# Second attention of a two-layer block: K's parts stacked in 128 rows, V as weights in two strips, probabilities normalised by POOL

## The chip, the cores and the metric

The kernel runs on one core of one Trainium2 chip. The metric is the device time of one execution in microseconds (us). Engines: PE is TensorE (PEld its weight loads), DVE is VectorE, ACT is ScalarE, POOL is GpSimd; SP's queue issues DMAs.

## The reference, cut to what matters

Two layers, each a cross-attention and a feed-forward network, over x of 32 batches x 100 tokens x 256; only the second attention is touched:

```
x = x + attention0(layernorm(x), ctx);  x = x + ffn0(layernorm(x))
q = (layernorm(x) @ Wq) * 64**-0.5      # 8 heads of 64
k, v = ctx @ Wk, ctx @ Wv               # ctx: 32 x 361 x 256
out = softmax(q k^T) v                  # per batch and head: 100 x 361 scores
x = x + out @ Wo + bo
x = x + ffn1(layernorm(x))              # 32 experts and a shared one
```

All arithmetic is fp32. An fp32r matmul is one pass over rounded operands; to keep precision a value is split into a high part and a low part, and a product of two split operands is taken as high x high + high x low + low x high (`split_product`, L56).

## The kernel before, in words

`program` (L2184) runs the stages one after another; `queries_block` writes the second layer's queries to `q_t` (4 chunks of 128 rows, two heads to a chunk), then `attention_block` (L710) runs with `lvl = 1`. Its loop goes over the 32 batches, and in a batch over the 8 heads; each engine's program is written out by hand, and semaphores join them. A pair of batches is the body of a hardware loop (`peeled`, L44).

In step h of batch b, PE does in this order: the scores of head h (`ps_s`, 100 x 362, three fp32r products: q high x k high, q high x k low, q low x k high); three transposes of the probabilities of two heads ago into `ps_p`; the product of the probabilities of four heads ago with V (`ps_o`, three fp32 products, probabilities as weights, V of 64 columns moving; an fp32 product is two matmul instructions); and a side task from `tasks` (L744): K of the next batch in steps 0, 1, 2, 4 (six fp32r products each), transposes of the output rows (OT) in step 5, V of the next batch in 5, 6, 7, the output projection (OP) in 7.

The heads of a chunk share 128 rows, so K is used whole, and the queries are spread: `spread_q` (POOL, L908 to L923) multiplies each chunk by a 0/1 mask `hmask` into `qm`, ACT casts that to the high part, and POOL subtracts to get the low part. DVE takes the row maximum (`neg_max`, L1006), ACT the exponential with its row sum (L1121), DVE copies transposed probabilities (`prob_t`, L1014), and once per batch DVE takes the reciprocal of the sums (L1019) and scales the output rows by it (`o_row`, L1026), which PE transposes and multiplies by Wo. ACT and DVE evacuate K as high and low part (`kt_s`, L1072 and L990), DVE evacuates V (L978). ACT and POOL split the context (L1080, L928).

Of the kernel before, what the change touches and what calls it, by code (L numbers as in the profile page):

```python
# [21 lines left out]
ds = bass.ds  # L22
# [687 lines left out]
def attention_block(nc, lvl, x, q_t, ident, heads, ctx_dram, wk_dram, wv_dram, wo_dram, bk_dram, bv_dram,  # L710
                    bo_dram, hmask_dram, q_dram, k_dram, stats):

    dk = D // heads if lvl == 0 else 64
    H = heads
    nch = H * dk // P
    HPC = P // dk
    TRANSPOSE_LAG, PV_LAG = 2, 4


    stack = 3 * dk <= P // 2


    VN = max(dk, 32)
    K_AHEAD = 2 if stack else 1
    CTX_STEP = 5 if stack else heads - 3
    K_STEPS = (8, 9, 11, 13)
    K_PIECES = len(K_STEPS)
    Q_PARTS, K_PARTS = (0, 1, 0), (0, 0, 1)
    if lvl == 0:
        tasks = [(3, "V", 0, 0), (5, "OT", 0, 0), (6, "OP", 0, 0), (8, "V", 1, 0), (10, "V", 2, 0), (12, "K", 0, 0),
                 (14, "K", 1, 0)]  # L740
        EVAC_LAG, X_BANKS = 1, 1
        s_bank = [h % 3 for h in range(H - 1)] + [1]
    else:
        tasks = [(0, "K", 0, 0), (1, "K", 1, 1), (2, "K", 2, 0), (4, "K", 3, 1), (5, "OT", 0, 0), (5, "V", 0, 1),  # L744
                 (6, "V", 1, 0), (7, "V", 2, 1), (7, "OP", 0, 0)]
        EVAC_LAG, X_BANKS = 0, 2
        s_bank = [h % 2 for h in range(H)]
    OT_STEP = next(s for s, k, _, _ in tasks if k == "OT")
    OP_STEP = next(s for s, k, _, _ in tasks if k == "OP")

    with ExitStack() as ctx:
        m = Memory(nc, ctx, f"a{lvl}")
        w_raw = m.sb("w_raw", [P, DC, nch * P])
        wk_s = [m.sb(f"wk_s{j}", [P, DC, nch * P], F32R) for j in range(2)]
        wv_s = [m.sb(f"wv_s{j}", [P, DC, nch * P], F32R) for j in range(2)]
        wo = m.sb("wo", [P, nch, D])
        bk = m.sb("bk", [P, nch])
        bv = m.sb("bv", [P, nch * P]) if bv_dram is not None else None
        bo = m.sb("bo", [S, D])
        QPC = hmask_dram.shape[1]  # L760
        hmask = m.sb("hmask", [P, QPC])
        ctx_t = [m.sb(f"ctx{j}", [P, DC, NKP]) for j in range(2)]
        ctx_s = [[m.sb(f"ctx{j}_s{i}", [P, DC, NKP], F32R) for i in range(2)] for j in range(2)]
        v = [m.sb(f"v{j}", [P, KC, nch * P]) for j in range(2)]
# [12 lines left out]
        row_inv = m.sb("row_inv", [S, H])
        prob = [m.sb(f"prob{j}", [S, NKP]) for j in range(4)]
        prob_t = [m.sb(f"prob_t{j}", [P, KC * S]) for j in range(4)]
        o_row = m.sb("o_row", [S, nch * P])  # L780
        o_t = m.sb("o_t", [P, nch, S])
        ps_s = [m.ps(f"ps_s{j}") for j in range(max(s_bank) + 1)]
        ps_p = [m.ps(f"ps_p{j}") for j in range(2)]
        ps_o = [m.ps(f"ps_o{j}") for j in range(2)]
        ps_x = [m.ps(f"ps_x{j}") for j in range(X_BANKS)]
        unused = ("qm_done", "q_hi") if stack else ("q_loaded", "k_stored", "k_loaded", "ks_ready")
        (loaded, cleared, w_loaded, w_ready, ctx_hi, ctx_ready, q_loaded, qm_done, q_hi, q_ready, k_done, k_hi,
         k_ready, k_stored, k_loaded, ks_ready, v_done, v_ready, xb_ready, scores_done, max_ready, prob_ready,
         pt_done, pt_ready, pv_done, inv_ready, o_ready, ot_done, ot_ready, out_done, x_ready) = (
            None if n in unused else m.sem(n) for n in  # L790
            ("loaded", "cleared", "w_loaded", "w_ready", "ctx_hi", "ctx_ready", "q_loaded", "qm_done", "q_hi",
             "q_ready", "k_done", "k_hi", "k_ready", "k_stored", "k_loaded", "ks_ready", "v_done", "v_ready",
             "xb_ready", "scores_done", "max_ready", "prob_ready", "pt_done", "pt_ready", "pv_done", "inv_ready",
             "o_ready", "ot_done", "ot_ready", "out_done", "x_ready"))
        ctx_loaded = [m.sem(f"ctx_loaded{j}") for j in range(2)]
        loads = [(wo, wo_dram), (hmask, hmask_dram)]
        if bk_dram is not None:
            loads += [(bk, bk_dram), (bv, bv_dram.partition_broadcast(P))]
        loads.append((bo, bo_dram.partition_broadcast(S)))
        LOADED = 16 * len(loads)  # L800
        CLEARED = 8 if stack else 6
        STACKED = 16 * 6

        def has_prev(b):
            return not (isinstance(b, int) and b == 0)

        def has_cur(b):
            return not (isinstance(b, int) and b >= NB)

        def has_next(b):  # L810
            return not (isinstance(b, int) and b >= NB - 1)

        def has_next2(b):
            return not (isinstance(b, int) and b >= NB - 2)

        def has_k(b):

            return has_next2(b) if K_AHEAD == 2 else has_next(b)

        def lagged(b, h, lag):  # L820

            if h >= lag:
                return b, h - lag, has_cur(b)
            return b - 1, H + h - lag, has_prev(b)

        def head_outputs(p):

            a = ps_o[p][0:S, 0:H * VN]
            return bass.AP(a.tensor, a.offset, [list(a.ap[0]), [VN // dk * VN, H * dk // VN], [VN + dk, VN // dk],
                                                [1, dk]])  # L830

        def load_ctx(engine, b, p):
            engine.dma_start(ctx_t[p][:, :, 0:NK],
                             ctx_dram[ds(b, 1)].rearrange("o p c s -> p (o c) s")).then_inc(ctx_loaded[p], 16)

        block = ctx.enter_context(nc.Block())

        @block.sync
        def _(sp):
            sp.dma_start(w_raw[:, :, :], wk_dram).then_inc(w_loaded, 16)  # L840
            if not stack:
                load_ctx(sp, 0, 0)
            for dst, src in loads:
                sp.dma_start(dst[tuple(slice(None) for _ in dst.shape)], src).then_inc(loaded, 16)
            if not stack:
                load_ctx(sp, 1, 1)
            sp.wait_ge(w_ready, 2)
            sp.dma_start(w_raw[:, :, :], wv_dram).then_inc(w_loaded, 16)

            def stacked(dram, j):  # L850

                return dram.rearrange("(pair j d) t -> j d pair t", j=2, d=dk)[j]

            def load_q(b):
                if not isinstance(b, int) or b >= 1:
                    sp.wait_ge(q_ready, b)
                for j in range(2):
                    for r, part in enumerate(Q_PARTS):
                        o = P // 2 * j + dk * r
                        sp.dma_start(q_raw[o:o + dk, :, :],  # L860
                                     stacked(q_dram[part], j)[:, :, ds(b * S, S)]).then_inc(q_loaded, 16)

            def stack_k(b):

                sp.wait_ge(k_ready, b * nch + nch)
                for part in range(2):
                    if part and (not isinstance(b, int) or b >= 1):
                        sp.wait_ge(ks_ready, b * K_PIECES)
                    sp.dma_start(k_dram[part].rearrange("(c p) n -> p c n", p=P),
                                 kt[0][part][:, :, :].bitcast(F32)).then_inc(k_stored, 16)  # L870
                sp.wait_ge(k_stored, b * 32 + 32)
                for j in range(2):
                    for r, part in enumerate(K_PARTS):
                        o = P // 2 * j + dk * r
                        sp.dma_start(k_raw[o:o + dk, :, :], stacked(k_dram[part], j)).then_inc(k_loaded, 16)

            if stack:
                sp.wait_ge(cleared, CLEARED)
                load_q(0)
# [1391 lines left out]
```

## Time and profile before

| | |
|---|---|
| median of 3 runs (lowest to highest) | 2848.62 us (2842.1 to 2849.4) |
| profiled execution: its time, its span | 2847.57 us, 2845.9 us |
| mean granted TensorE clock | 0.924 |
| busy over the span: PE, DVE, ACT, POOL | 86%, 59%, 39%, 39% |

The span runs from the first to the last instruction. The second attention has its first instruction at 1179 us and its last at 1869 us. Busy shares are unions: instructions of one engine that overlap in the record count once. A timeline row gives a start, a length and what ran; with "x6" it is six instructions merged, and the start of the next row on the same engine tells how fast the engine went through them better than the length, since the length holds the last one's way through the array.

### The profile page before, as it was taken

The numbers are of one execution on the slowest core, as the hardware profiler recorded it, in microseconds if no ns is written. First come the engines' busy times: TensorE is split into PE (matmuls) and PEld (weight loads), VectorE is DVE, ScalarE is ACT, GpSimd is POOL, SyncE is SP. The second block draws the span as 40 slices with busy tenths as digits, with TensorE's granted clock in tenths as the row PEclk, the third lists the DMA queues.
The fourth block names the chain that finished last, engine by engine and source line by source line (L and its number), as shares of the span: only waits on it lengthen the run. The fifth ranks groups of instructions, "written<-read, shape, count | busy, mean of one in ns | idle before, by whom it ended". The sixth has DMA issues, their size and how long they took to land. (4 is left out here: it accounts for less than half of the span.)

```text
span 2845.9 us, 53551 instructions
## 1 busy us (share of the span) xinstructions
PE 2455.9 (86%) x18413; PEld 2209.9 (78%) x18413; DVE 1670.9 (59%) x3587; ACT 1099.7 (39%) x2245; POOL 1122.3 (39%) x1060
## 2 busy tenths in 40 slices
PE   4399999995288872699999999935999999999999
PEld 2278888874288871499999999935999999999998
DVE  6477777767266655355555555535555555555555
ACT  1155555553266630144444444312333333333333
POOL 2444444534566653223232332202333333333333
PEclk9599999995699985899999999966999999999999
DMA  3355455523355531100000000030000000000001
GB/s 108 109 115 120 109 118 117 119 63 124 120 191 182 178 112 46 45 17 21 16 21 16 16 21 16 6 94 17 18 17 11 17 17 17 11 17 17 12 16 47
DMA packets 105005, 174.11 MB, mean 61 GB/s; under 512 B 21876, under 2 KB 86204, under 8 KB 99260
## 3 DMA queue, kind: packets, MB, share of 16 engines
q1 hardware_dynamic: 85372, 136.70, 16.8%
q0 software_dynamic: 19520, 35.91, 4.5%
q8 instruction: 70, 1.15, 0.2%
q14 instruction: 43, 0.35, 0.0%
HBM read 109.76 MB, written 26.87 MB: 48 GB/s over the span
## 5 line engine op out<-in xcount | busy, mean ns | idle before, releaser
L2083 POOL TENSOR_TENSOR e_hid_s<-e_hid,e_hid_s 128x512 fp32r<-128x512 f32 (+1 forms) x231 | 271.7, 1176 | 536.8 <-ACT e_hid_s L2143 535.9
L2112 DVE TENSOR_TENSOR e_hid<-e_sg,e_ps_u 128x512 f32<-128x512 f32 (+1 forms) x231 | 145.6, 630 | 385.2 <-ACT e_sg L2136 318.5
L61 PE MATMUL e_ps_g<-all_x_s,e_w_s 128*128 128x512 f32 (+1 forms) x1386 | 325.5, 370 | 31.2 <-POOL e_w_s L2075 31.2
L2096 DVE SCALAR_TENSOR_TENSOR all_acc<-e_ps_d,e_wt,all_acc 128x256 f32<-128x256 f32 x825 | 343.0, 475 | 1.2 <-PE e_ps_d L61 1.2
L61 PEld LDWEIGHTS e_ps_d<-e_w_s,e_hid_s 128*128 128x128 f32 x2475 | 325.2, 190 | 12.3 <-POOL e_hid_s L2083 2.0
L61 PE MATMUL e_ps_d<-e_w_s,e_hid_s 128*128 128x256 f32 x2475 | 332.6, 282 | 1.4 <-POOL e_hid_s L2083 1.4
L61 PE MATMUL e_ps_u<-all_x_s,e_w_s 128*128 128x512 f32 (+1 forms) x1386 | 320.0, 366 | 0.0
L436 DVE TENSOR_REDUCE a_neg_max<-a_ps_e 100x1 f32<-100x361 f32 x512 | 248.1, 526 | 70.5 <-PE a_ps_e L619 69.6
L61 PEld LDWEIGHTS e_ps_g<-all_x_s,e_w_s 128*128 128x128 f32 x1386 | 240.9, 190 | 54.7 <-POOL e_w_s L2075 31.3
L61 PEld LDWEIGHTS e_ps_u<-all_x_s,e_w_s 128*128 128x128 f32 x1386 | 253.4, 188 | 31.7
L1121 ACT ACTIVATE a_prob<-a_ps_s,a_neg_max 100x361 f32<-100x361 f32 x256 | 144.7, 565 | 337.7 <-DVE a_neg_max L1006 337.7
L61 PE MATMUL a_ps_x<-a_ctx_s,a_wk_s 128*128 128x362 f32 x1152 | 242.1, 347 | 26.0 <-POOL a_wv_s L938 19.6
L2143 ACT CAST e_hid_s<-e_hid 128x512 fp32r<-128x512 f32 (+1 forms) x231 | 132.9, 575 | 340.4 <-DVE e_hid L2112 227.7
L61 PE MATMUL a_ps_x<-a_wv_s,a_ctx_s 128*128 128x512 f32 (+2 forms) x1152 | 245.6, 349 | 7.6 <-DVE a_o_row L465 6.5
L922 POOL TENSOR_TENSOR a_qs_s<-a_qm,a_qs_s 128x800 fp32r<-128x800 f32 x32 | 61.3, 1917 | 420.4 <-ACT a_qs_s L1085 420.4
L61 PEld LDWEIGHTS a_ps_x<-a_ctx_s,a_wk_s 128*128 128x128 f32 x1152 | 192.9, 195 | 38.6 <-issue 20.2
L2136 ACT ACTIVATE e_sg<-e_ps_g 128x512 f32<-128x512 f32 (+1 forms) x231 | 127.7, 553 | 241.4 <-PE e_ps_g L61 239.5
L61 PEld LDWEIGHTS a_ps_x<-a_wv_s,a_ctx_s 128*128 128x128 f32 (+1 forms) x1152 | 179.8, 187 | 33.0 <-DVE a_o_row L465 13.8
L521 ACT ACTIVATE a_prob_t<-a_ps_g 128x600 f32<-128x600 f32 x256 | 170.4, 666 | 48.7 <-PE a_ps_g L609 48.7
L1338 POOL TENSOR_TENSOR w_w_s<-w_w,w_w_s 128x1024 fp32r<-128x1024 f32 x74 | 175.0, 2402 | 23.5 <-ACT w_w_s L1332 23.1
L61 PE MATMUL a_ps_s<-a_kt_s,a_qs_s 128*100 128x362 f32 x768 | 177.1, 338 | 0.5 <-ACT a_prob L1121 0.5
L1252 PE MATMUL a_ps_o<-a_v,a_prob_t 128*100 128x64 f32 x1536 | 169.5, 247 | 0.0
(209 smaller groups left out, 4448.0 us busy)
## 6 DMA issues: line engine op xcount, KB each, us to landing
w_w<-in_w SPq DMA_DIRECT2D x40, 1024.0 KB, 6.8
a_ks<-a_kt_s SPq DMA_DIRECT2D x256, 90.2 KB, 3.0
e_w<-in_we SPq DMA_DIRECT2D x33, 384.0 KB, 3.0
a_ctx<-in_ctx POOLq DMA_DIRECT2D x32, 361.0 KB, 3.6
a_ks<-a_kt_s POOLq DMA_DIRECT2D x128, 90.2 KB, 2.9
a_ctx<-in_ctx SPq DMA_DIRECT2D x32, 361.0 KB, 3.4
a_qs<-q_parts SPq DMA_DIRECT2D x96, 100.0 KB, 4.1
q_parts<-q_q_s SPq DMA_DIRECT2D x16, 400.0 KB, 2.5
```

What stands on the lines that cost most here:

```text
L61: ins = nc.tensor.matmul(out, x, y, start=first and n == 0, stop=last and n == len(parts) - 1)
L436: nc.vector.tensor_reduce(neg_max[:, b % 2, h:h + 1], ps_e[n % 2][0:S, 0:NK], AX.X, ALU.max, negate=True).then_inc(max_ready, 1)
L521: nc.scalar.activation(prob_t[n % 4][:, :], ps_g[n % 2][:, G_AT:G_AT + GW], ACT.Exp).then_inc(p_ready, 1)
L922: nc.gpsimd.tensor_tensor(qs[p][1][:, :, :], qm[:, :, :], qs[p][0][:, :, :].bitcast(F32), ALU.subtract).then_inc(q_ready, 1)
L1121: nc.scalar.activation(prob[h % 4][:, 0:NK], ps_s[s_bank[h]][0:S, 0:NK], ACT.Exp, bias=neg_max[:, p, h:h + 1], accum_out=row_sum[:, p, h:h ...
L1252: ins = nc.tensor.matmul(ps_o[pv][0:S, hv * VN:(hv + 1) * VN], prob_t[hv % 4][:, kc * S:(kc + 1) * S], v[pv][:, kc, f:f + VN], start=(kc = ...
L1338: tensor_tensor(low, w, high.bitcast(F32), ALU.subtract).then_inc(self.w_low, 1)
L2083: nc.gpsimd.tensor_tensor(hid_s[q][1][:, 0:cols], hid[q][:, 0:cols], hid_s[q][0][:, 0:cols].bitcast(F32), ALU.subtract).then_inc(hid_low, 1)
L2096: nc.vector.scalar_tensor_tensor(acc[:, t, :], ps_d[k][:, 0:D], wt[p][:, t:t + 1], acc[:, t, :], ALU.mult, ALU.add).then_inc(acc_ready, 1)
L2112: nc.vector.tensor_tensor(hid[q][:, 0:cols], sg[q][:, 0:cols], ps_u[q][:, 0:cols], ALU.mult).then_inc(hid_ready, 1)
L2136: nc.scalar.activation(sg[q][:, 0:cols], ps_g[q][:, 0:cols], ACT.Silu).then_inc(s_ready, 1)
L2143: nc.scalar.copy(hid_s[q][0][:, 0:cols], hid[q][:, 0:cols]).then_inc(hid_high, 1)
```

## The change

`attention1_block` takes the place of `attention_block`; the loops are written out over all batches. K's high part of one head takes 64 rows and its low part the other 64, so one product with q (high part in both halves) gives q high x k high + q high x k low, and a second one with q's low part (zero in the other half) the third term. ACT writes K's high part twice, DVE its low part to `kl`, and SP's queue moves that to the other 64 rows by SBUF to SBUF DMAs. The queries' high part comes from ACT, for the swapped half after a DMA. DVE takes a reciprocal per head, POOL scales the probabilities by it before they are transposed. V is the weight operand (64 columns), the transposed probabilities move (100 columns); two heads write to the two 64-row halves of `ps_v`, which is the transposed output already. `hmask` goes.

```diff
-def attention_block(nc, lvl, x, q_t, ident, heads, ctx_dram, ...):
+def attention1_block(nc, x, q_t, ident, ctx_dram, wk_dram, wv_dram, wo_dram, bo_dram):
+    T_LAG, PV_LAG = 3, 5
...
+        # SP
+            def swap_q(b):
+                if b >= 2:
+                    sp.wait_ge(q_high, 4 * (b - 1))
+                sp.dma_start(q_sw[b % 2][64:128, :, :], q_t[0:64, :, at]).then_inc(q_swapped[b % 2], 16)
+                sp.dma_start(q_sw[b % 2][0:64, :, :], q_t[64:128, :, at]).then_inc(q_swapped[b % 2], 16)
+            def stack_k(b, c):
+                sp.wait_ge(k_low, NCH * b + c + 1)
+                sp.dma_start(ks[b % 2][64:128, c, 0, :].bitcast(F32), kl[0:64, c, :].bitcast(F32)
+                sp.dma_start(ks[b % 2][0:64, c, 1, :].bitcast(F32), kl[64:128, c, :].bitcast(F32)
...
+            for b in range(-1, NB):
+                if exists(b + 1):
+                    swap_q(b + 1)
+                if exists(b + 3) and b + 3 >= 2:
+                    sp.wait_ge(ctx_low, b + 2)
+                    load_ctx(b + 3)
+                for c in range(NCH):
+                    if exists(b + 1):
+                        stack_k(b + 1, c)
...
+        # POOL
+            def normalise(n):
+                pool.wait_ge(inv_ready, n + 1)
+                nc.gpsimd.tensor_scalar(prob[n % 6][:, 0:NK], prob[n % 6][:, 0:NK], row_inv[:, b % 2, h:h + 1], None,
+                                        ALU.mult).then_inc(n_ready, 1)
...
+                    if head_exists(n - 1):
+                        normalise(n - 1)
+                    if h == 1 and exists(b + 1):
+                        split_q(b + 1)
+                    if h == 3 and exists(b - 1):
+                        add_bo(b - 1)
+                    if h == 5 and exists(b + 2):
+                        split_ctx(b + 2)
...
+        # DVE
+                    if head_exists(n):
+                        reduce(n)
+                    if h == 0 and exists(b):
+                        evacuate_v(b, 2)
+                    if 1 <= h <= NCH and exists(b + 1):
+                        k_lower(b + 1, h - 1)
+                    if head_exists(n - 1):
+                        invert(n - 1)
+                    if head_exists(n - T_LAG):
+                        copy_transposed(n - T_LAG)
+                    if h == 5 and exists(b - 1):
+                        add_out(b - 1)
+                    if h >= 6 and exists(b + 1):
+                        evacuate_v(b + 1, h - 6)
...
+        # ACT
+                nc.scalar.copy(ks[b % 2][:, c, :, :], ps_x[c % 2][:, 0:NKE].unsqueeze(1).to_broadcast([P, 2, NKE])
+                               ).then_inc(k_high, 1)
...
+            split_w(wk_s, wk_loaded)
+            act.wait_ge(cleared, CLEARED)
...
+                    if 1 <= h <= NCH and exists(b + 1):
+                        k_upper(b + 1, h - 1)
+                    if head_exists(n):
+                        probs(n)
+                    if h == 0 and exists(b + 1):
+                        own_q(b + 1)
+                    if h == 3 and exists(b - 1):
+                        copy_out(b - 1)
+                    if h == 4 and exists(b + 2):
+                        split_ctx(b + 2)
+                    if h in (5, 6) and exists(b + 1):
+                        swapped_q(b + 1, h - 5)
...
+        # PE
+                if h == 0:
+                    pe.wait_ge(k_stacked[b % 2], STACKED * (b // 2 + 1))
+                    pe.wait_ge(q_low, 2 * b + 2)
+                    pe.wait_ge(q_high, 4 * b + 4)
+                if n >= 3:
+                    pe.wait_ge(p_ready, n - 2)
+                for i, q in enumerate((qh, ql)):
+                    ins = nc.tensor.matmul(ps_s[n % 3][0:S, 0:NKE], q[b % 2][:, h, :], ks[b % 2][:, h // 2, h % 2, :],
...
+                pe.wait_ge(t_ready, n + 2)
+                for kc in range(KC):
+                    rows = min(P, NK - kc * P)
+                    for j in two:
+                        ins = nc.tensor.matmul(ps_v[64 * j:64 * j + DK, p * S:(p + 1) * S],
+                                               v[b % 2][0:rows, kc, (2 * p + j) * DK:(2 * p + j + 1) * DK],
+                                               prob_t[(n + j) % 4][0:rows, kc * S:(kc + 1) * S],
...
+                    if head_exists(n):
+                        scores(n)
+                    if head_exists(n - T_LAG):
+                        transpose(n - T_LAG)
+                    if h % 2 == 1 and head_exists(n - PV_LAG):
+                        weighted(n - PV_LAG)
+                    if h < NCH and exists(b + 1):
+                        project_k(b + 1, h)
+                    if h == 4 and exists(b - 1):
+                        project_out(b - 1)
+                    if h >= 5 and exists(b + 1):
+                        project_v(b + 1, h - 5)
```

## Rows read from the trace of the kernel before

**Rows 1.** Windows: stretch, us, busy of PE, PEld, DVE, ACT, POOL; PEclk, DMA, GB/s.
```profile
1500.00:1600.00 100.00, 100.00 (x724) 92.60 (x723) 57.94 (x126) 43.63 (x112) 31.99 (x35) 1.00 0.07 18
```

**Rows 2.** Timeline of PE, parts of one batch.
```profile
1507.73 0.51 PE L1203 MATMUL a_ps_x<-all_ident,a_o_row 100*128 100x100 f32 x4
1508.02 1.64 PE L61 MATMUL a_ps_x<-a_wv_s,a_ctx_s 128*128 128x512 f32 x6
1509.50 0.66 PE L61 MATMUL a_ps_s<-a_kt_s,a_qs_s 128*100 128x362 f32 x3
1510.00 0.42 PE L1239 MATMUL a_ps_p<-all_ident,a_prob 100*128 100x100 f32 x3
1510.25 0.66 PE L1252 MATMUL a_ps_o<-a_v,a_prob_t 128*100 128x64 f32 x6
1510.73 1.65 PE L61 MATMUL a_ps_x<-a_wv_s,a_ctx_s 128*128 128x512 f32 x6
...
1514.92 1.89 PE L1209 MATMUL a_ps_x<-a_wo,a_o_t 128*100 128x256 f32 x8
1516.46 0.85 PE L61 MATMUL a_ps_s<-a_kt_s,a_qs_s 128*100 128x362 f32 x3
...
1517.87 1.24 PE L61 MATMUL a_ps_x<-a_ctx_s,a_wk_s 128*128 128x362 f32 x6
1518.95 0.66 PE L61 MATMUL a_ps_s<-a_kt_s,a_qs_s 128*100 128x362 f32 x3
```

**Rows 3.** Timeline of the first attention, where V lies in four strips.
```profile
403.28 0.50 PEld L632 LDWEIGHTS a_ps_v<-a_prob_t,a_v 128*32 128x32 f32 x24
403.28 0.72 PE L632 MATMUL a_ps_v<-a_prob_t,a_v 128*32 128x100 f32 x24
...
403.93 0.25 PEld L619 LDWEIGHTS a_ps_e<-a_ks,a_qs 96*100 96x100 f32 x2 [0.15 <-issue]
```

**Rows 4.** Lines by form, 1220 to 1830 us: busy, mean ns | idle before, releasers.
```profile
L61 PE MATMUL a_ps_s<-a_kt_s,a_qs_s 128*100 128x362 f32 x708 | 163.1, 338 | 0.0
...
L1121 ACT ACTIVATE a_prob<-a_ps_s,a_neg_max 100x361 f32<-100x361 f32 x236 | 133.4, 565 | 314.0 <-DVE a_neg_max L1006 314.0
L1006 DVE TENSOR_REDUCE a_neg_max<-a_ps_s 100x1 f32<-100x361 f32 x236 | 124.1, 526 | 1.7
...
L1014 DVE COPY a_prob_t<-a_ps_p 128x300 f32<-128x300 f32 x236 | 108.5, 460 | 0.0
...
L990 DVE TENSOR_TENSOR a_kt_s<-a_ps_x,a_kt_s 128x362 fp32r<-128x362 f32 x117 | 62.5, 535 | 113.9 <-ACT a_kt_s L1072 113.9
...
L916 POOL TENSOR_TENSOR a_qm<-l_q_t,a_hmask 128x200 f32<-128x200 f32 x120 | 58.8, 522 | 17.1 <-PE a_ps_s L61 17.1
L922 POOL TENSOR_TENSOR a_qs_s<-a_qm,a_qs_s 128x800 fp32r<-128x800 f32 x30 | 57.5, 1918 | 405.7 <-ACT a_qs_s L1085 405.7
...
L1072 ACT CAST a_kt_s<-a_ps_x 128x362 fp32r<-128x362 f32 x117 | 54.1, 462 | 32.4 <-PE a_ps_x L61 28.3
...
L1019 DVE RECIPROCAL a_row_inv<-a_row_sum 100x8 f32<-100x8 f32 x29 | 5.6, 193 | 0.0
```

**Rows 5.** Lines by form of POOL over the whole span (last stage).
```profile
L2083 POOL TENSOR_TENSOR e_hid_s<-e_hid,e_hid_s 128x384 fp32r<-128x384 f32 x99 | 100.7, 1017 | 158.4 <-ACT e_hid_s L2143 157.5
```

**Rows 6.** Page, part 6: DMA issues, KB each, median us from issue to landing.
```profile
a_ks<-a_kt_s SPq DMA_DIRECT2D x256, 90.2 KB, 3.0
```

**Rows 7.** Timeline, beginning and end of the second attention.
```profile
1178.94 0.34 SPq L840 DMA_DIRECT2D a_w_raw<-in_wk  x1
...
1186.87 1.04 ACT L1090 CAST a_wk_s<-a_w_raw 128x1024 fp32r<-128x1024 f32 x1 [14.50 <-DMA a_bo<-in_bo]
...
1210.11 0.66 PE L61 MATMUL a_ps_s<-a_kt_s,a_qs_s 128*100 128x362 f32 x3
...
1847.50 0.85 PE L61 MATMUL a_ps_s<-a_kt_s,a_qs_s 128*100 128x362 f32 x3
...
1868.36 0.42 DVE L1046 TENSOR_TENSOR all_x<-a_ps_x,all_x 100x256 f32<-100x256 f32 x1 [4.84 <-PE a_ps_x L1209]
```

More of the change, by code:

```diff
@@ L795, in attention_block @@
[L795 to L808, printed above, removed]
@@ L841, in _ @@
[L841 to L861, printed above, removed]
@@ L863, in stack_k @@
[L863 to L875, printed above, removed]
@@ new lines, in split_q @@
+            def split_q(b):
+                at = slice(b * S, (b + 1) * S)
+                pool.wait_ge(q_high, 4 * b + 2)
+                if b >= 2:
+                    pool.wait_ge(s_done, (b - 1) * H)
+                for j in two:
+                    rows = slice(64 * j, 64 * j + 64)
+                    nc.gpsimd.tensor_tensor(halves(ql[b % 2])[rows, :, j, :], q_t[rows, :, at],
+                                            halves(qh[b % 2])[rows, :, j, :].bitcast(F32), ALU.subtract).then_inc(q_low, 1)
+                    pool.wait_ge(q_low, 2 * b + j + 1)
@@ L957, in _ @@
-            peeled(nc.gpsimd, NB, batch)
+            pool.wait_ge(loaded, 32)
+            for b in range(-1, NB + 1):
+                for h in range(H):
+                    n = b * H + h
+                    if head_exists(n - 1):
[6 more added lines that the diff above has]
+                        split_ctx(b + 2)
@@ L1052, in batch, with reduce @@
[L1052 to L1057 removed]
+            def reduce(n):
+                b, h = n // H, n % H
+                dve.wait_ge(s_done, n + 1)
+                nc.vector.tensor_reduce(neg_max[:, b % 2, h:h + 1], ps_s[n % 3][0:S, 0:NK], AX.X, ALU.max,
+                                        negate=True).then_inc(max_ready, 1)
@@ L1091, in _ @@
-            split_w(wk_s, 0)
-            split_ctx(0, 0, 0)
-            split_w(wv_s, 1)
-            if not stack:
-                split_q(0, 0)
-            split_ctx(1, 0, 1)
-            for c in range(nch):
-                evac_k(0, 0, c)
-            def copy_stacked_k(b, p, piece):
-                if piece == 0:
-                    act.wait_ge(k_loaded, b * STACKED + STACKED)
-                    if not isinstance(b, int) or b >= 2:
-                        act.wait_ge(scores_done, (b - 1) * H)
-                pairs = slice(piece * H // 2 // K_PIECES, (piece + 1) * H // 2 // K_PIECES)
-                nc.scalar.copy(ks[p][:, pairs, :], k_raw[:, pairs, :]).then_inc(ks_ready, 1)
@@ L1142, in batch, with split_w, split_ctx @@
-            def batch(b, half, p):
-                for h in range(H):
-                    step(b, half, p, h)
-            peeled(nc.scalar, NB, batch)
-            for h in range(OT_STEP + 1):
-                step(NB, NB // 2, 0, h)
+            def split_w(w_s, sem):
+                act.wait_ge(sem, 16)
+                nc.scalar.copy(w_s[0][:, :, :], w_raw[:, :, :]).then_inc(w_high, 1)
+            def split_ctx(b):
+                act.wait_ge(ctx_loaded[b % 2], 16 * (b // 2 + 1))
+                if b >= 2:
+                    act.wait_ge(v_done, KC * (b - 1))
+                nc.scalar.copy(ctx_s[b % 2][0][:, :, :], ctx_t[b % 2][:, :, :]).then_inc(ctx_high, 1)
@@ new lines, in k_upper, with own_q @@
+            def k_upper(b, c):
+                act.wait_ge(k_done, NCH * b + c + 1)
+                if b >= 2 and c == 0:
+                    act.wait_ge(s_done, (b - 1) * H)
+                nc.scalar.copy(ks[b % 2][:, c, :, :], ps_x[c % 2][:, 0:NKE].unsqueeze(1).to_broadcast([P, 2, NKE])
+                               ).then_inc(k_high, 1)
+            def own_q(b):
+                at = slice(b * S, (b + 1) * S)
+                if b >= 2:
+                    act.wait_ge(s_done, (b - 1) * H)
+                for j in two:
+                    rows = slice(64 * j, 64 * j + 64)
+                    nc.scalar.copy(halves(qh[b % 2])[rows, :, j, :], q_t[rows, :, at]).then_inc(q_high, 1)
@@ new lines, in swapped_q, with copy_out @@
+            def swapped_q(b, j):
+                act.wait_ge(q_swapped[b % 2], 32 * (b // 2 + 1))
+                rows = slice(64 - 64 * j, 128 - 64 * j)
+                nc.scalar.copy(halves(qh[b % 2])[rows, :, j, :], q_sw[b % 2][rows, :, :]).then_inc(q_high, 1)
+            def copy_out(b):
+                act.wait_ge(pv_done, 4 * b + 4)
+                if b >= 1:
+                    act.wait_ge(out_done, b)
+                nc.scalar.copy(o_t[:, :, :].rearrange("p c s -> p (c s)"), ps_v[:, 0:NCH * S]).then_inc(o_ready, 1)
@@ L1177, in project_k, with project_out @@
                 ins.then_inc(k_done, 1)
-            def project_v(p, kc, bank):
+            def project_out(b):
+                pe.wait_ge(o_ready, b + 1)
+                if exists(b + 2):
+                    pe.wait_ge(k_low, NCH * (b + 2) + 3)
+                for c in range(NCH):
+                    ins = nc.tensor.matmul(ps_x[0][0:S, 0:D], o_t[:, c, :], wo[:, c, :], start=(c == 0),
+                                           stop=(c == NCH - 1))
+                ins.then_inc(out_done, 1)
```

564 lines of the change are left out of this document (157 added, 407 removed).

## The prediction

> **What bounds the kernel now.** I read the windows first, because the shares of the page average stages with different limits. In a stretch in the middle of the second attention PE is busy 100.00 of 100 us at PEclk 1.00, which is the 2.4 GHz level, while DVE has 58, ACT 44 and POOL 32 [rows 1]. So there PE is the bound, and a microsecond off PE's own work is a microsecond off the time as long as PE keeps its supply. Second, the lines by form: the long idle times stand with ACT waiting for the maximum and POOL waiting for ACT [rows 4], and PE's groups show 0.0. Those waits are the slack of engines that are not the bound. Third, PE's timeline of one batch, which gives the price of each piece as the distance from its start to the next start [rows 2]; the lengths there overlap and can't be added. Last, the whole loop: the first scores of batch 0 start at 1210.11 and those of batch 31 at 1847.50 [rows 7], 637.4 us for 31 batches, 20.56 each.
>
> **PE, part by part.** A batch holds 8 heads.
>
> Scores: three products take 0.50 (1509.50 to 1510.00) [rows 2]. One product lasts 0.338 [rows 4] and three together 0.66, so they follow each other at (0.66 - 0.338) / 2 = 0.16. The change leaves two: 0.16 less a head, 1.3 a batch. Bounds: if the next weight load lies open behind a run of two, only 0.08 goes, 0.65 a batch; all three products can't go, so 1.3 is also nearly the most.
>
> V: a head now takes 0.48 (1510.25 to 1510.73), a pair 0.96, for 12 instructions with 100 columns of weights. Two strips of 64 columns do not occur in the trace. The nearest row is the first attention, which has four strips of 32, the same 100 moving columns and the same 12 x 64 = 24 x 32 = 768 columns of weights: its 24 instructions start at 403.28 and the next product's weights at 403.93, 0.65, of which 0.15 is idle time of the sequencer on leaving the strips [rows 3]. I take 0.65 a pair. The change saves 0.31 a pair, 1.2 a batch. Bounds: below, without the 0.15, 0.50 a pair, 1.8 saved a batch. Above, if the two strips do not run side by side: an instruction alone then costs what four take side by side in that row, 4 x (0.65 - 0.15) / 24 = 0.083; 12 x 0.083 + 0.15 = 1.15 a pair, and 0.8 a batch is lost.
>
> The Trainium skill (TensorE: Matmul & The Clock Gate, LDWEIGHTS) puts a weight load at its columns divided by 1.2 in ns, so 12 loads of 64 columns would take 0.64 and a pair 0.79; that would give back 0.14 x 4 x 31 = 17 us of the gain. By the same rule the 24 loads of 32 columns would take 0.64 too, but the row has them all inside 0.50 [rows 3]; loads into different strips overlap in this trace, and I stay with the row.
>
> The transposes of the output rows, 0.29 (1507.73 to 1508.02) [rows 2], go: V as weights gives the output transposed. K's and V's projections, the transposes of the probabilities and the output projection keep their instructions and shapes (the last V chunk has 105 columns of weights for 128, its 512 moving columns stay).
>
> PE's sum: 1.3 + 1.2 + 0.3 = 2.8 a batch, 20.56 to about 17.8.
>
> **What has to be hidden under 17.8 a batch.** From the windows, a batch of 20.6 holds 12.0 us of DVE, 9.0 of ACT and 6.6 of POOL [rows 1].
>
> POOL loses the four masks (522 each) and the low part of 800 columns (1918) [rows 4]: 4.0. It gains two subtractions of 400 columns; the row of 384 columns is 1017 [rows 5], so 2.1 together. And it gains eight scalings of 361 columns. No tensor-scalar operation on POOL stands in the trace. Bounds: 522, the two-input row of 200 columns [rows 4], and 1017, the two-input row of 384 [rows 5]; I take 0.95, near the second, since the lengths are alike. POOL comes to 6.6 - 4.0 + 2.1 + 7.6 = 12.3 of 17.8. It is covered up to (17.8 - 4.7) / 8 = 1.6 a scaling.
>
> DVE keeps maxima (526), copies (460), K's low parts (535) [rows 4] and V; eight reciprocals replace one of 193, at most 1.4 more; the scaling of the output rows goes. About 13 of 17.8.
>
> ACT: K's high part is written twice, 724 columns. Bounds: 462, the cast of 362 columns [rows 4], and twice that; I take 0.76, since part of the 462 is start-up. Four times 0.3 more, four casts of queries at about 0.5 for one of 800 columns: about 11.5 of 17.8.
>
> Nothing of this is near the bound, so what remains is the order of the queues. I follow a step (its length on PE: scores 0.34, transposes 0.25, every second step a V pair 0.65, and K 1.08 (1517.87 to 1518.95), V chunk 1.48 (1508.02 to 1509.50) or projection 1.54 (1514.92 to 1516.46) [rows 2]; 1.7 to 2.7, mean 2.2). From a step's start: scores have landed at 0.6, the maximum is there at 1.1, the exponential (565 and its sum) at 1.8. The reciprocal comes in the next step behind that step's maximum and K's low part, the scaling is done by 2.2 + 1.7 + 1.0 = 4.9, and the transposes that now wait for it (`n_ready` for the probabilities themselves) stand three steps on, at 6.6 + 0.3: 2 us of slack. If it is late, PE's whole queue stands behind it. POOL's longest detour is the low part of the queries in step 1 (2.1); the next scaling is then about 1 us later, inside that slack.
>
> The tightest place is the V pair in steps 1 and 3. It waits for the copy that DVE makes last in the step before: maximum until 1.1, K's low part until 1.6 (it waits for ACT's double write, ready at about 1.0), reciprocal, copy until 2.2. PE reaches the V pair at 1.67 + 0.34 + 0.25 = 2.26. It just fits; each 0.1 too little costs 0.1 x 2 x 31 = 6 us. I give 0.1 a batch for it.
>
> K's stacking: the last chunk's low part is there about 1.6 into step 4, two issues and 3.0 to land [rows 6] bring it to about 6; scores that wait for it (`k_stacked`) stand at 9.6. Behind the waiting `stack_k` on SP stand the next query swap and context load, both needed five steps later or more. Hidden, as are the waits for `q_low` and `q_high`; if the cover were gone, PE would stand still once a batch for what is missing.
>
> **Beginning and end.** ACT first waited for all small loads, until 1186.87, though Wk, issued at 1178.94, should have landed 3.0 later [rows 6, 7]. It now waits for Wk alone: 4 us earlier, and the chain behind (two splits, the load of Wv) is the same. The last batch has no projections; from its first scores to the last addition, 1847.50 to 1868.36 is 20.9 [rows 7]. There steps are bound by latency; with fewer products, and no scaled rows and transposes behind the last V pair, but with a reciprocal and a scaling before it, I give 3 less (0 to 5).
>
> **Sum.** 31 x (2.8 - 0.1) = 84, and 4 + 3: 91 us. The profiled execution took 2847.57 (span 2845.9), 1 below the median of 2848.62, so 2757 against it and about 2757 to 2758 as a median; I say 2757.
>
> **The rivals.**
> 1. The side engines don't keep up everywhere. For it: the 0.06 at the V pair, and ACT's two query casts in step 0, behind which the first double write stands. Against it: each engine is under three quarters busy, three score banks and lags of 3 and 5 steps. A wait of 0.25 at each of four V pairs is 1 us a batch: 31 less gain, 2788.
> 2. The strips don't run side by side, so the V edit doesn't do what it says. For it: the trace has only strips of 32. Against it: those clearly overlap [rows 3]. V pairs cost 0.5 more than forecast, 2.0 a batch, 62 us: 2819.
> 3. Slower: POOL becomes the bound. Place: the scaling in front of the transposes. Price: POOL's batch is 4.7 + 8 N; it sets the time from N = 1.6 and makes the kernel slower than before from N = 2.0; at N = 2.4 a batch takes 23.9, 31 x 3.3 = 104 more, 2950. For it: no such row in the trace, and POOL's long rows run about 2.5 ns a column. Against it: that rate gives 0.95.
> 4. More gain: leaving the strips costs nothing (0.6 a batch) and there is no stall: 2757 - 22 = 2735.
>
> **How the numbers follow.** Forecast 58%, its own range 2740 to 2775; rival 1 22%; rival 2 7%; rival 3 3%; rival 4 10%. The range from 2730 to 2800 takes in the forecast, rivals 4 and 1 and the bound on the scores (20 us); left out are rivals 2 and 3 and the far end of 1. A measurement of this kernel can tell about 0.3%, 8.5 us. Of the cases only rival 3 lies above 2857, and between it and the rest a mixture of stalls might just cancel the gain: faster 0.94, same 0.02, slower 0.04.
>
> **What would show it.** After the change the distance between a batch's first scores and the next one's should be 17.8 to 18.0, with PE still busy 100 of 100 and two products in 0.34. V pairs should take 0.65 to the next start. A scaling on POOL should last 0.5 to 1.0, and POOL be busy under three quarters. Wrong if windows in the loop show PE below 97%, with waits of PE on `prob_t` (rival 1) or on POOL (rival 3), or if V pairs take 1.15 (rival 2).

## The result and the profile after

The changed kernel takes 2778.71 us (median of 4 runs, 2777.01 to 2781.93); the kernel before took 2847.41 (4 runs). The ratio is 0.9761, 95% interval 0.9745 to 0.9776. The forecast was 2757: PE's work became shorter as told, but only 69 us of the 91 arrived.

The profiled span went from 2845.9 to 2775.3, 70.6 less. Cut at the same places as [rows 7]:

```profile
1173.31 0.34 SPq L782 DMA_DIRECT2D a_w_raw<-in_wk  x1
```
```profile
1176.95 1.04 ACT L918 CAST a_wk_s<-a_w_raw 128x1024 fp32r<-128x1024 f32 x1 [10.22 <-DMA a_w_raw<-in_wk]
```
```profile
1200.79 0.33 PE L993 MATMUL a_ps_s<-a_ks,a_qh 128*100 128x362 f32 x1
...
1778.55 0.39 PE L993 MATMUL a_ps_s<-a_ks,a_qh 128*100 128x362 f32 x1
```
```profile
1796.44 0.42 DVE L894 TENSOR_TENSOR all_x<-a_ps_x,all_x 100x256 f32<-100x256 f32 x1 [3.39 <-PE a_ps_x L1041]
```

| stretch | before | after | less | forecast |
|---|---|---|---|---|
| up to the load of Wk | 1178.94 | 1173.31 | 5.6 | 0 |
| load of Wk to first scores | 31.2 | 27.5 | 3.7 | 4 |
| first scores, batch 0 to 31 | 637.4 | 577.8 | 59.6 | 84 |
| first scores of batch 31 to last addition | 20.9 | 17.9 | 3.0 | 3 |
| behind it | 977.5 | 978.9 | -1.3 | 0 |

The 5.6 lies ahead of everything that the change touches, and in the eleven traces of the experiments below, which run the same code up to there, this load starts anywhere from 1174.75 to 1184.19. So it is scatter and no part of the change's effect: of the 91 us that the prediction adds up, 66 arrived in this trace (3.7, 59.6 and 3.0). The beginning and the tail came as forecast; what is missing lies in the loop. Below I measure the loop by the mean distance of the first 31 of ACT's 32 output copies (`copy_out`), 30 distances, which leaves out the ends. The first and the last of them before, and the same after:

```profile
1239.77 0.48 ACT L1129 COPY a_o_t<-a_ps_x 128x400 f32<-128x400 f32 x1
...
1856.07 0.48 ACT L1129 COPY a_o_t<-a_ps_x 128x400 f32<-128x400 f32 x1
```
```profile
1227.18 0.48 ACT L960 COPY a_o_t<-a_ps_v 128x400 f32<-128x400 f32 x1
...
1783.45 0.49 ACT L960 COPY a_o_t<-a_ps_v 128x400 f32<-128x400 f32 x1
```

That is 20.54 us a batch before and 18.54 after. Forecast were 2.7 less: 17.84.

The window that answers to [rows 1]:

```profile
1500.00:1600.00 100.00, 98.62 (x752) 83.84 (x751) 64.58 (x176) 62.26 (x144) 74.41 (x65) 1.00 0.29 70
```

PE, 100.00 busy before, now lacks 1.4%. POOL has gone from 32 to 74. Waits of PE and of its loads between 1230 and 1750 (us in total, times, longest) name one place only:

```profile
PEld a_ps_p L1002 <- POOL a_prob L828: 16.7, 28, 0.6
```
```profile
PE a_ps_p L1002 <- POOL a_prob L828: 7.8, 28, 0.3
```

Once a batch the transposes wait for POOL's scaling. PE's timeline shows where, and the new prices beside [rows 2]:

```profile
1500.89 0.42 PE L1002 MATMUL a_ps_p<-all_ident,a_prob 100*128 100x100 f32 x3
1501.24 0.74 PE L1016 MATMUL a_ps_v<-a_prob_t,a_v 128*64 128x100 f32 x12
1501.90 1.26 PE L61 MATMUL a_ps_x<-a_ctx_s,a_wk_s 128*128 128x362 f32 x6
...
1503.34 0.42 PE L1002 MATMUL a_ps_p<-all_ident,a_prob 100*128 100x100 f32 x3
1503.54 1.24 PE L61 MATMUL a_ps_x<-a_ctx_s,a_wk_s 128*128 128x362 f32 x6
...
1507.07 0.32 PE L993 MATMUL a_ps_s<-a_ks,a_qh 128*100 128x362 f32 x1
1507.23 0.33 PE L993 MATMUL a_ps_s<-a_ks,a_ql 128*100 128x362 f32 x1
1507.82 0.48 PE L1002 MATMUL a_ps_p<-all_ident,a_prob 100*128 100x100 f32 x3 [0.26 <-POOL a_prob L828]
1508.13 1.89 PE L1041 MATMUL a_ps_x<-a_wo,a_o_t 128*100 128x256 f32 x8
...
1519.14 0.33 PE L993 MATMUL a_ps_s<-a_ks,a_qh 128*100 128x362 f32 x1
1519.31 0.33 PE L993 MATMUL a_ps_s<-a_ks,a_ql 128*100 128x362 f32 x1
1519.47 0.42 PE L1002 MATMUL a_ps_p<-all_ident,a_prob 100*128 100x100 f32 x3
```

Two products take 0.33 (1519.14 to 1519.47) and a V pair 0.66 to the next start (1501.24 to 1501.90), as forecast. In step 4 the transposes start 0.59 after the second product (1507.23 to 1507.82) where 0.16 is usual. And from the transposes to a V pair it is 0.35 (1500.89 to 1501.24), in all four odd steps, where [rows 2] has 0.25 to the product with V; to a projection it is 0.20 (1503.34 to 1503.54).

Lines by form, 1220 to 1750 (busy, mean ns | idle before), answering to [rows 4, 5]:

```profile
L828 POOL TENSOR_SCALAR a_prob<-a_prob,a_row_inv 100x361 f32<-100x361 f32 x228 | 271.3, 1193 | 132.7 <-DVE a_row_inv L869 129.8
...
L940 ACT CAST a_ks<-a_ps_x 128x724 fp32r<-128x724 f32 x116 | 88.5, 763 | 19.8 <-PE a_ps_x L61 15.0
...
L821 POOL TENSOR_TENSOR a_ql<-l_q_t,a_qh 64x400 fp32r<-64x400 f32 x58 | 60.3, 1039 | 2.3
```

The scaling takes 1193 ns, outside the bounds that the prediction gave it (522 to 1017). How it comes to be late, in the timelines of ACT, DVE and POOL:

```profile
1500.59 1.06 ACT L949 CAST a_qh<-l_q_t 64x400 fp32r<-64x400 f32 x2
1501.68 0.76 ACT L940 CAST a_ks<-a_ps_x 128x724 fp32r<-128x724 f32 x1
```
```profile
1502.47 0.54 DVE L881 TENSOR_TENSOR a_kl<-a_ps_x,a_ks 128x362 fp32r<-128x362 f32 x1 [0.86 <-ACT a_ks L940]
1502.92 0.15 DVE L869 RECIPROCAL a_row_inv<-a_row_sum 100x1 f32<-100x1 f32 x1
...
1504.45 0.15 DVE L869 RECIPROCAL a_row_inv<-a_row_sum 100x1 f32<-100x1 f32 x1
```
```profile
1503.17 1.19 POOL L828 TENSOR_SCALAR a_prob<-a_prob,a_row_inv 100x361 f32<-100x361 f32 x1 [1.21 <-DVE a_row_inv L869]
1504.33 2.14 POOL L821 TENSOR_TENSOR a_ql<-l_q_t,a_qh 64x400 fp32r<-64x400 f32 x2
1506.57 2.36 POOL L828 TENSOR_SCALAR a_prob<-a_prob,a_row_inv 100x361 f32<-100x361 f32 x2
```

Read downwards: ACT's two query casts of step 0 delay the first double write of K. DVE stands 0.86 for that, with head 0's reciprocal queued behind. So POOL starts head 0's scaling late, at 1503.17, then splits the queries for 2.14, and only then, at 1506.57, scales head 1, whose reciprocal was there at 1504.60 and whose transposes PE wants from 1507.4 on.

### The profile page after: what moved, and what is told of

Same layout as the page of the kernel before. It is cut to its first block and busy times, and to the rows that moved or that the text cites. A ratio compares the mean times of both kernels' runs of the same rounds, so it can differ in the third digit from the quotient of the medians.

```text
span 2775.3 us, 52091 instructions
## 1 busy us (share of the span) xinstructions
PE 2376.5 (86%) x18029; PEld 2087.7 (75%) x18029; DVE 1668.3 (60%) x3781; ACT 1172.4 (42%) x2341; POOL 1364.3 (49%) x1222
## 5 line engine op out<-in xcount | busy, mean ns | idle before, releaser
L828 POOL TENSOR_SCALAR a_prob<-a_prob,a_row_inv 100x361 f32<-100x361 f32 x256 | 304.5, 1193 | 151.8 <-DVE a_row_inv L869 148.8
L61 PE MATMUL a_ps_x<-a_wv_s,a_ctx_s 128*128 128x256 f32 (+3 forms) x1152 | 246.7, 350 | 7.8 <-DVE a_o_row L465 6.4
L861 DVE TENSOR_REDUCE a_neg_max<-a_ps_s 100x1 f32<-100x361 f32 x256 | 136.4, 533 | 187.5 <-PE a_ps_s L993 183.1
L373 POOL DMA_DIRECT2D a_qs<-a_mt x128 | 66.1, 521 | 220.3 <-ACT a_mt L515 220.1
```

Of the source, the lines that this page charges most:

```text
L61: ins = nc.tensor.matmul(out, x, y, start=first and n == 0, stop=last and n == len(parts) - 1)
L828: nc.gpsimd.tensor_scalar(prob[n % 6][:, 0:NK], prob[n % 6][:, 0:NK], row_inv[:, b % 2, h:h + 1], None, ALU.mult).then_inc(n_ready, 1)
L861: nc.vector.tensor_reduce(neg_max[:, b % 2, h:h + 1], ps_s[n % 3][0:S, 0:NK], AX.X, ALU.max, negate=True).then_inc(max_ready, 1)
```

## The experiments

Theory: the loop lacks 0.70 us a batch because PE waits 0.45 for this chain, where 0.1 was allowed for, and because entering the strips costs 0.1 four times. Rival: these are places where PE would stand anyway, and other engines set the pace. Each kernel is the changed one with the edit shown. Its time stands beside its ratio to the kernel before, timed on the same chip; the last column is the distance of the output copies.

| run | us | ratio, 95% interval | us a batch |
|---|---|---|---|
| changed kernel | 2778.71 | 0.9761 (0.9745 to 0.9776) | 18.54 |
| e1_splitq_later | 2769.41 | 0.9718 (0.9701 to 0.9735) | 18.09 |
| e8_ownq_earlier | 2767.85 | 0.9708 (0.9690 to 0.9725) | 18.09 |
| e2_no_scaling | 2764.20 | 0.9699 (0.9678 to 0.9720) | 18.09 |
| e5_two_input | 2764.55 | 0.9713 (0.9697 to 0.9729) | 18.09 |
| e3_v_by_fours | 2773.68 | 0.9733 (0.9717 to 0.9750) | 18.27 |
| e6_no_strips | 2834.63 | 0.9956 (0.9942 to 0.9970) | 20.10 |
| e7_third_product | 2807.56 | 0.9860 (0.9843 to 0.9876) | 19.38 |
| e10_strips_in_turn | 2796.17 | 0.9820 (0.9805 to 0.9835) | 18.98 |
| e138_all_three | 2747.10 | 0.9645 (0.9628 to 0.9661) | 17.50 |
| e1385_all_four | 2745.24 | 0.9643 (0.9630 to 0.9656) | 17.43 |
| e1395_by_eights | 2732.43 | 0.9603 (0.9590 to 0.9616) | 17.10 |

**The wait, from four sides.** First POOL's order:

```diff
-                    if h == 1 and exists(b + 1):
+                    if h == 2 and exists(b + 1):
                         split_q(b + 1)
```

> GpSimd's split of the queries moved from step 1 to step 2, behind the next scaling. Theory A (of the 0.78 us that a batch of the loop takes over the forecast, 0.42 is TensorE's wait for the scaling ahead of the transposes of step 4, and that wait comes from GpSimd's queue: scaling 0, split 2.14 us, scaling 1): scaling 1 ends 2.1 us earlier, the wait goes, the loop falls from 18.64 to about 18.2 us a batch, 13 us over 31 batches, 2765 us. Rival B (TensorE would have stood there for something else, or the wait turns up at the next transposes, now behind scaling 2): the loop stays at 18.6, 2775 to 2779 us.

Then the root of the chain on ACT:

```diff
-                    if h == 0 and exists(b + 1):
-                        own_q(b + 1)
+                    if b == -1 and h == 0:
+                        own_q(0)
+                    if h == 7 and exists(b + 2):
+                        own_q(b + 2)
```

> ScalarE's two casts of the queries' own rows taken out of step 0 and done in step 7 of the batch before, for the batch after the next; GpSimd's queue as it was. Theory A1 (the root of the wait for the scaling is ScalarE's 1.06 us ahead of the first double write of K, through K's lower part and the reciprocal on VectorE, to the scaling): the scaling of head 0 starts about 1 us earlier, the 0.42 us wait goes, 18.2 us a batch, 2765 us. Theory A2 (GpSimd's queue is the root, however early it starts): the wait stays, 18.6, 2777 us.

Then the scaling left out (the calls of `normalise` go as well, and DVE's wait for them; the probabilities stay unnormalised):

```diff
-                pe.wait_ge(n_ready, n + 1)
+                pe.wait_ge(p_ready, n + 1)
```

> GpSimd's scaling is left out and the transposes wait for the exponentials alone (the probabilities are then not normalised). Theory A (all that the scaling costs is the 0.42 us wait a batch): the same as with the split moved, 18.2 us a batch, 2765 us. Rival B (GpSimd's 1.19 us scalings also hold up other work, by memory or by VectorE's waits): below 18.0 a batch, under 2758 us. Rival C (the wait costs nothing): 18.6, 2777 us.

And last the form of the scaling:

```diff
-                nc.gpsimd.tensor_scalar(prob[n % 6][:, 0:NK], prob[n % 6][:, 0:NK], row_inv[:, b % 2, h:h + 1], None,
-                                        ALU.mult).then_inc(n_ready, 1)
+                nc.gpsimd.tensor_tensor(prob[n % 6][:, 0:NK], prob[n % 6][:, 0:NK],
+                                        row_inv[:, b % 2, h:h + 1].to_broadcast([S, NK]), ALU.mult).then_inc(n_ready, 1)
```

> GpSimd's scaling written as a product of two tensors (the second one the reciprocal, repeated over the columns) in place of tensor-scalar; all else as in the changed kernel. Theory A (the form sets its price, and the two-input form runs at the 2.65 ns a column of its 384-column row): 0.96 us in place of 1.19, scaling 1 ends 0.46 us earlier, the 0.42 us wait ahead of the transposes of step 4 goes, 18.1 us a batch by the distance of the output copies in place of 18.54, 2764 us. Rival B (the price lies in the 361 columns or in the repeated operand): 1.19 or more, no gain, 2777 or slower.

All four end at 18.09 us a batch with no wait of PE or its loads left between 1230 and 1750. Three rows show it: a window of the run with the split moved, a window of the run without the scaling, and the scaling's line in the two-input run:

```profile
1500.00:1600.00 100.00, 100.00 (x772) 85.98 (x768) 65.39 (x179) 63.21 (x146) 77.14 (x68) 1.00 0.32 74
```
```profile
1230.00:1750.00 520.00, 520.00 (x3949) 445.78 (x3947) 338.62 (x917) 319.59 (x744) 129.25 (x113) 1.00 0.30 72
```
```profile
L828 POOL TENSOR_TENSOR a_prob<-a_prob,a_row_inv 100x361 f32<-100x361 f32 x208 | 162.4, 786 | 192.7 <-DVE a_row_inv L869 190.6
```

PE is busy 100.00 of 100 and 520.00 of 520. Theories A and A1 hold, the rivals fall: without the scaling POOL has 129 us of work in 520 and the batch is no shorter than with the split moved. So all that the scaling costs the loop is this one wait, 0.45 x 31 = 14 us; by the ratios the four kernels are 12 to 18 us faster than the changed one. It is no single thing's fault: making the chain 2.1 us earlier (the split), about 1 us (the casts) or 0.8 us (two scalings, 0.41 less each) was enough each time. The two-input form was cheaper than its theory said: 786 ns, not 960.

**What PE's pieces are worth.** One product back in the scores:

```diff
-                for i, q in enumerate((qh, ql)):
+                for i, q in enumerate((qh, ql, ql)):
...
-                                           start=(i == 0), stop=(i == 1))
+                                           start=(i == 0), stop=(i == 2))
```

> The scores get a third product back (the low part of the queries once more; the scores are then not right), which has the length of the one removed. Theory A (TensorE sets the time of the loop and a product costs 0.16 us): 8 x 0.16 = 1.3 us a batch more, 41 us: 2818 us. If the wait for the scaling (0.45 a batch) is hidden by the longer steps: 0.85 a batch, 26 us, 2803. Rival B (other engines set the time of the loop, so that the scores' term was not worth what was forecast): under 2790.

```profile
1500.00:1600.00 100.00, 100.00 (x759) 86.85 (x757) 60.34 (x165) 58.54 (x135) 71.26 (x62) 1.00 0.28 67
```

PE is busy throughout, so the wait is hidden under the longer steps, and the run is to be held against 18.09: its 19.38 is 1.29 more, 8 x 0.161. The scores' term is right, and it is the second case of theory A. The time, 2807.56, lies between its two figures and nearer the second, 2803.

Then V without strips:

```diff
-                for kc in range(KC):
-                    rows = min(P, NK - kc * P)
-                    for j in two:
-                        ins = nc.tensor.matmul(ps_v[64 * j:64 * j + DK, p * S:(p + 1) * S],
-                                               v[b % 2][0:rows, kc, (2 * p + j) * DK:(2 * p + j + 1) * DK],
+                for j in two:
+                    for kc in range(KC):
+                        rows = min(P, NK - kc * P)
+                        ins = nc.tensor.matmul(ps_v[:, p * S:(p + 1) * S],
+                                               v[b % 2][0:rows, kc, 2 * p * DK:(2 * p + 2) * DK],
```

> The weighted sums without strips: each head's probabilities pass under the 128 columns of both heads of the pair, so six loads of 128 columns and six full products, one head after the other (the output rows are then not right). Theory A (two strips run side by side and that is what the V edit is worth): a pair takes about twice 0.48 = 0.96 us in place of 0.67, less the 0.1 of entering, 0.2 a pair, 0.8 a batch, some 25 us: 2802 us, at most 2815. Rival B (the strips run one after the other, and the 0.67 is mere instruction issue): no slower than 2780. Should the wait for the scaling be hidden by the longer pairs, 0.45 a batch less: 2788.

The sign is theory A's, the size is neither theory's: 2834.63, above the 2815 that A gave as the most. PE's timeline:

```profile
1502.71 0.42 PE L1002 MATMUL a_ps_p<-all_ident,a_prob 100*128 100x100 f32 x3
1502.97 1.50 PE L1016 MATMUL a_ps_v<-a_prob_t,a_v 128*128 128x100 f32 x12
1504.25 1.61 PE L61 MATMUL a_ps_x<-a_wv_s,a_ctx_s 128*105 128x512 f32 x6
```

A pair takes 1.28 (1502.97 to 1504.25), 12 records at 107 ns, not twice the 0.48 of [rows 2], 80 ns a record, where a head had 100 columns of weights. The expectation had left out that 128 columns cost more than 100. So this run can't tell whether the gain is two strips at a time or just fewer columns to load. It does show one more thing: from the transposes to the full-width pair it is 0.26 (1502.71 to 1502.97), so the 0.35 goes with the strips. The next run changes only the order (on top of the split moved, so that PE has no wait):

```diff
-                for kc in range(KC):
-                    rows = min(P, NK - kc * P)
-                    for j in two:
+                for j in two:
+                    for kc in range(KC):
+                        rows = min(P, NK - kc * P)
                         ins = nc.tensor.matmul(ps_v[64 * j:64 * j + DK, p * S:(p + 1) * S],
```

> With the split of the queries in step 2 (18.09 us a batch, TensorE always busy): the three products of one strip first, then the three of the other, in place of taking the strips in turn; same instructions, same results. In the full-width run a load of 128 columns and its product followed the one before at 107 ns; in the grouped run 12 loads of 64 columns took 0.51 us, 43 ns each, less than half of 107. Theory A (a load into one strip passes beside the other strip's product): a pair now costs at least the 0.64 that 12 x 53 give, 0.13 more, 0.5 a batch, and at most 12 x 0.083, 0.5 more, 2 us a batch: 18.6 to 20.1 us a batch, 2785 to 2830 us. Rival B (the order is nothing to the array; the strips only make loads shorter): 18.1, 2765 to 2769.

```profile
1501.12 0.42 PE L1002 MATMUL a_ps_p<-all_ident,a_prob 100*128 100x100 f32 x3
1501.47 0.96 PE L1016 MATMUL a_ps_v<-a_prob_t,a_v 128*64 128x100 f32 x12
1502.36 1.66 PE L61 MATMUL a_ps_x<-a_wv_s,a_ctx_s 128*128 128x512 f32 x6
```

A pair takes 0.89 in place of 0.67, and the batch 18.98, 0.89 more: four pairs at 0.22. The same instructions cost a third more when neighbours share a strip. So the order matters, which rival B denied, and by an amount within theory A's bounds. That it is one strip's load passing beside the other strip's product is A's reading; no row shows that by itself.

**Entering and leaving the strips.** Two pairs in a row:

```diff
-        prob_t = [m.sb(f"prob_t{j}", [P, KC * S]) for j in range(4)]
+        prob_t = [m.sb(f"prob_t{j}", [P, KC * S]) for j in range(8)]
...
-                    if h % 2 == 1 and head_exists(n - PV_LAG):
+                    if h % 4 == 3 and head_exists(n - PV_LAG):
+                        weighted(n - PV_LAG - 2)
                         weighted(n - PV_LAG)
```

> The weighted sums of two pairs of heads issued one after the other in steps 3 and 7, in place of one pair in each odd step; eight buffers for the transposed probabilities in place of four; the work is the same. Theory A (going from full-width weights into the strips costs about 0.1 us, and going out 0.15 us more than the next work's own time, each time, four times a batch): two entries and exits a batch fewer, 0.5 us, the loop at 18.1, 2762 us. Rival B (the gap before a pair is the array's filling that any change of work costs, or is another wait): 18.6, 2777 us. If the pairs come later than the buffers allow, it is slower than 2779.

```profile
1501.96 0.42 PE L1002 MATMUL a_ps_p<-all_ident,a_prob 100*128 100x100 f32 x3
1502.53 1.26 PE L61 MATMUL a_ps_x<-a_ctx_s,a_wk_s 128*128 128x362 f32 x6
...
1503.95 0.42 PE L1002 MATMUL a_ps_p<-all_ident,a_prob 100*128 100x100 f32 x3
1504.31 1.26 PE L1016 MATMUL a_ps_v<-a_prob_t,a_v 128*64 128x100 f32 x24
1505.49 1.26 PE L61 MATMUL a_ps_x<-a_ctx_s,a_wk_s 128*128 128x362 f32 x6
```
```profile
PEld a_ps_x L61 <- DVE a_kl L881: 9.5, 28, 0.4
```

Two pairs take 1.18 (1504.31 to 1505.49) for 2 x 0.67: the second costs 0.51, so leaving costs 0.16. Where a pair went, the transposes lead to a projection, 0.20 in place of 0.35. So a grouping saves 0.16 + 0.15, about 0.3, twice a batch 0.6. Only 0.27 arrived. The wait for the scaling is still there, and a second one is new: steps are shorter now where no pair stands, and the third K chunk, which needs the first one's low part off the bank, starts 0.57 behind the transposes (1501.96 to 1502.53), 0.37 more than the usual 0.20. In the timelines its root is again the pair of casts in step 0; no run tests that by itself. So the three edits go together:

> The three edits together: GpSimd's split of the queries in step 2, ScalarE's casts of the own rows in step 7, the weighted sums two pairs at a time. Theory A (the waits are gone and TensorE is always busy; then each grouping saves an entry and an exit, 0.3 us, twice a batch): 18.09 - 0.6 = 17.5 us a batch by the distance of the output copies, 2777 - 31 x 1.04 = about 2745 us. Rival B (the grouped pairs bring a wait of their own, as VectorE's lower part of K ahead of the third K chunk, 0.34 a batch in the run with grouping alone): 17.85 a batch, 2756. Rival C (the gains do not add): 18.09, 2765.

```profile
1500.00:1600.00 100.00, 100.00 (x804) 88.41 (x803) 67.44 (x184) 64.96 (x150) 78.55 (x68) 1.00 0.32 77
```

17.50 a batch, PE busy throughout, 2747.10: theory A, and the 0.6 that grouping should save is there, 18.09 to 17.50. Two more runs: the two-input scaling as a fourth edit, and then all four pairs in one go (`range(12)` for the buffers):

```diff
-                    if h % 4 == 3 and head_exists(n - PV_LAG):
-                        weighted(n - PV_LAG - 2)
-                        weighted(n - PV_LAG)
+                    if h == 3 and exists(b - 1):
+                        for p in range(4):
+                            weighted((b - 1) * H + 2 * p)
```

> The three edits together and the scaling as a product of two tensors. Theory A (TensorE is always busy in the loop already, so a shorter scaling gives only what lies on the path before the first and behind the last batch, some 0.4 us each): 17.5 us a batch, 2745 to 2747 us. Rival B (GpSimd's shorter rows free memory or VectorE for TensorE's supply): under 2743.

> As the kernel with all four edits, but all four pairs of a batch one after the other in step 3 of the next batch, with 12 buffers for the transposed probabilities. Theory A (each grouping saves an entry and an exit, 0.27 to 0.3 us): two of four are left, one goes: 0.3 a batch, 17.2 us a batch, 9 us less, about 2737; the tail may give back 1. Rival B (2.2 us of weighted sums in a row starve the scores or stop VectorE's copies): 17.5 or more, 2746 or slower.

The fourth edit gives nothing that can be told from the third's result (0.9643 beside 0.9645): theory A. By eights it is 2732.43:

```profile
1511.98 0.42 PE L1004 MATMUL a_ps_p<-all_ident,a_prob 100*128 100x100 f32 x3
1512.34 2.29 PE L1018 MATMUL a_ps_v<-a_prob_t,a_v 128*64 128x100 f32 x48
1514.56 1.25 PE L61 MATMUL a_ps_x<-a_ctx_s,a_wk_s 128*128 128x362 f32 x6
```
```profile
1500.00:1600.00 100.00, 100.00 (x810) 89.38 (x810) 69.59 (x191) 66.31 (x154) 62.14 (x70) 1.00 0.33 79
```

Four pairs take 2.22, three more of 0.52 behind the first 0.67. The batch is 0.33 shorter, where theory A had 0.3 for one entry and exit fewer, and the scores don't starve: PE is busy 100.00 of 100. This version beats both kernels, the one before by 4.0% and the changed one by about 1.6%.

## Why the prediction was right, and where it was off

- **The time.** 2778.71 lies inside 2730 to 2800, but above the forecast's own 2740 to 2775: the room left for rival 1 and for the scores' bound takes it in. Of the signs named, the two products (0.33), the V pair (0.66) and POOL (74.41, under three quarters) came as told; the batch (18.54 for 17.8 to 18.0), PE (98.62 for 100, above the 97 below which the prediction had called itself wrong) and the scaling (1.19 for at most 1.0) did not. What the loop lacks has two causes of about equal size, the stall and the way into the strips, and only the stall was among the rivals. That they came to no more than the room for rival 1 is partly luck.
- **PE as the bound of the loop: right.** With the wait gone PE is busy 100.00 of 100 again, and a product more or less is worth its 0.16.
- **Scores, 1.3 a batch: right**, measured 1.29. **Beginning and tail: right** (3.7 and 3.0 us for 4 and 3). The 0.3 for the transposes of the output rows has no run of its own; the sum below leaves no room for a large error in it.
- **V pair at 0.65: right in itself** (0.66), and so was the split into 0.50 and 0.15 read from the four strips (0.51 and 0.16 measured). What was missed is the way in: 0.35 from the transposes instead of 0.25. The prediction put it at nothing, since it took a pair's distance from the pair's own start, in [rows 3] too. 4 x 0.1 covers the 0.35 by which 18.09 lies above 17.74, the forecast without its stall; smaller differences, such as 0.20 for 0.25 to a projection, make up the rest. The Trainium skill (TensorEngine Tiling (Array Packing), Key Properties) says that a change of tiling mode drains the engine. The traces agree that a change costs time, 0.10 in and 0.16 out; whether a drain is what it pays for, no row shows.
- **Going by the row and not by the load rule: right.** The rule that the prediction cites from the Trainium skill (TensorE: Matmul & The Clock Gate, LDWEIGHTS) gives 0.64 for 12 loads of 64 columns. With the strips alternating they took 0.51 with their products; with one strip after the other 0.89 less 0.16 for leaving, 0.73. So across strips the measurement decides. The rule's 107 ns for 128 columns is what the run without strips shows, 12 in 1.28.
- **The step that failed: "2 us of slack" ahead of the transposes, with POOL's detour "inside that slack".** Three of its pieces were off at once: the scaling at 1.19 for 0.95 (the upper bound 1.017 came from another form of instruction), the late start of head 0 behind ACT's casts, and the split added to both, so that head 1's scaling began 2.0 after its reciprocal (1504.60 to 1506.57) and not "about 1 us later". The casts stood in rival 1, but as a threat to V pairs; they struck at the scaling. What was allowed for stalls, 0.1 a batch, became 0.45, and at another place. So rival 1's mechanism came beside the forecast's, at less than half of its price: 14 us, 3 of them allowed for, where it had 31.
- **POOL as the bound (rival 3): no.** The wait stands at rival 3's place, the transposes, and is on POOL, the sign that the prediction gave for it. But POOL is under 80% in every run, and taking two thirds of its loop work away brought no more than reordering it.

## What to carry to other kernels

Where every engine has room, follow the one worst item of a queue through the engines with the latest start of each step, not the mean step; here one late cast on ACT reached PE through DVE and POOL. A form of instruction that no trace shows has no upper bound in the rows of another form. Take the distance of a new piece from the piece before it as well as to the next one, or its entry goes uncounted. Group work that changes the array's shape, and alternate the strips inside: here an entry and exit cost about 0.3, whether one, two or four pairs stood between.

## What the runs showed of the hardware

- POOL's tensor-scalar form on 100x361 took 1193 ns, the two-tensor form with the scalar repeated along the columns 786.
- 12 loads of 64 columns with products of 100: 0.51 us with the two strips alternating, 0.73 with one strip after the other (0.67 and 0.89 to the next start, less 0.16 for leaving); full width, 12 of 128 columns: 1.28.
- Going into the strips costs 0.10 more than going on to a full-width product with V and 0.15 more than going on to a projection; coming out costs 0.16.
